# Extra identity products on TensorE in the first four steps of an attention loop

**Profiler page.** The page is one execution under the profiler, slowest core; times in us unless marked ns, Lnnn a source line. Parts: engine busy times, 40 slices in busy tenths (PEclk is TensorE's granted clock), DMA queues, the critical chain, the costliest instruction groups (busy, mean ns, idle before and its releaser), DMA issues. The chain is left out here.

```text
span 1724.1 us, 28491 instructions
## 1 busy us (share of the span) xinstructions
PE 1249.5 (72%) x9739; PEld 908.1 (53%) x9770; DVE 845.1 (49%) x1946; ACT 581.1 (34%) x1126; POOL 324.7 (19%) x320
## 2 busy tenths in 40 slices
PE   6699999710799999658934366664807799199997
PEld 6466666610455555336623245553706588167775
DVE  3546666440111111269979799998785111012221
ACT  0124343410222222122334488886646111011111
POOL 0101111027810000167400000000010720023332
PEclk9659999555899999868955555555555899699999
DMA  2410000071421111111111100000000332111110
GB/s 85 175 36 1 0 0 1 1 228 29 101 55 49 46 49 35 37 35 42 26 36 62 39 25 21 21 21 0 1 0 24 99 96 76 61 34 44 43 31 7
DMA packets 85805, 76.24 MB, mean 44 GB/s; under 512 B 28816, under 2 KB 77436, under 8 KB 85030
## 3 DMA queue, kind: packets, MB, share of 16 engines
q1 hardware_dynamic: 56620, 54.76, 10.6%
q0 software_dynamic: 21120, 14.30, 3.6%
q10 hardware_dynamic: 8000, 6.32, 1.4%
HBM read 42.98 MB, written 26.50 MB: 40 GB/s over the span
## 5 line engine op out<-in xcount | busy, mean ns | idle before, releaser
L867 DVE TENSOR_TENSOR m_hid<-m_p_a,m_silu 128x448 f32<-128x448 f32 x64 | 40.0, 625 | 303.9 <-ACT m_silu L854 303.9
L780 POOL DMA_INDIRECT expert_in<-m_xn_all,m_to_row x64 | 83.6, 1306 | 80.6 <-issue 80.6
L1917 PE MATMUL rb_p_h<-r_up,r_xt 96*128 (+1 forms) x256 | 93.7, 509 | 0.6 <-ACT r_xt L1939 0.6
L813 PE MATMUL m_p_y<-m_down,m_hid 128*112 128x192 f32 x512 | 87.3, 329 | 7.1 <-DVE m_hid L867 7.1
L1348 PE MATMUL q_p_r<-q_y_qk,q_x_b 128*128 128x512 bf16 x64 | 35.6, 556 | 75.7 <-ACT q_o_all L1319 56.3
L941 POOL DMA_INDIRECT q_got<-expert_out,from_row x64 | 83.6, 1306 | 24.8 <-issue 13.9
L813 PEld LDWEIGHTS m_p_y<-m_down,m_hid 128*112 128x112 f32 x512 | 82.3, 177 | 10.9 <-DVE m_hid L867 10.9
L1958 DVE SCALAR_TENSOR_TENSOR r_y<-rb_p_y,r_xin,r_kept 128x192 f32<-128x192 f32 x32 | 13.4, 418 | 137.3 <-PE rb_p_y L1927 137.3
L854 ACT ACTIVATE m_silu<-m_p_g 128x448 f32<-128x448 f32 x64 | 34.8, 544 | 129.5 <-PE m_p_g L828 129.5
L1751 PE MATMUL r_p_h<-r_xt_all,r_up 96*128 96x372 f32 x192 | 64.5, 494 | 10.1 <-DMA r_b_com<-in_b_down 10.1
L805 PE MATMUL m_p_x<-ident,m_xin 112*128 112x112 f32 x128 | 16.5, 274 | 73.2 <-DMA m_xin<-expert_in 73.2
(11 more groups left out here) (383 smaller groups left out, 3036.3 us busy)
## 6 DMA issues: line engine op xcount, KB each, us to landing
m_xin<-expert_in SPq DMA_DIRECT2D x16, 336.0 KB, 3.4
expert_out<-m_y ACTq DMA_DIRECT2D x16, 336.0 KB, 2.8
r_down<-in_down SPq DMA_DIRECT2D x9, 576.0 KB
expert_in<-a_zero SPq DMA_DIRECT2D x5, 1024.0 KB
q_y_qk<-q_i_qk SPq DMA_DIRECT2D x32, 144.0 KB, 2.0
q_i_qk<-q_y_qk SPq DMA_DIRECT2D x32, 144.0 KB, 2.0
m_up<-in_up SPq DMA_DIRECT2D x8, 512.0 KB, 9.9
routed_in<-a_blank SPq DMA_DIRECT2D x1, 3104.0 KB
```

Source lines behind the costliest of these rows:

```text
L780: pool.indirect_dma_start(out=g.xg[:, :], out_offset=bass.IndirectOffsetOnAxis(ap=to_row[:, k, s:s + 1], axis=0), in_=g.xn_all[:, s, :], i ...
L813: last = nc.tensor.matmul(p_y[0:TILE, t // 2, t % 2 * D:t % 2 * D + D], hid[:, (j - 1) % 2, f, t * TILE:t * TILE + TILE], down[:, (j - 1) ...
L867: nc.vector.tensor_tensor(hid[:, j % 2, f], p_a[:, f % 2, 0:SLOT], silu[:, f % 2], ALU.mult)\
L1917: last = nc.tensor.matmul(p_h[:, j % 2 * 2 + half, 0:HH], xt[0:KH + k, j % 2, k], one(up[0:KH + k, :, k], e_n)[:, half * HH:half * HH + HH ...
```

**Timings so far.**

- median of 3 runs: 1715.67 us (1715.62 to 1840.81)
- the profiled execution's own time: 1725.84 us
- its span: 1724.1 us
- mean granted TensorE clock: 0.767
- TensorE busy: 1249.5 us (72%)
- weight loads busy: 908.1 us (53%)
- VectorE busy: 845.1 us (49%)
- ScalarE busy: 581.1 us (34%)
- GpSimd busy: 324.7 us (19%)

**Computes.**

```python
def _L0_attn_ref(x, w_inp, b_inp, w_out, b_out, omega):   # x: layernorm(h), 32 x 93 x 192
    c = jnp.einsum('ble,eo->blo', x, w_inp[0]) + b_inp
    q, k, v = jnp.split(c, 3, axis=2)                      # 12 heads of 16
    ...
    qf = _rfm_softmax(q, omega, query=True)                # exp of projections on 16 features
    kf = _rfm_softmax(k, omega, query=False)
    ...
    rhs = jnp.cumsum(kf[..., None, :] * vl[..., :, None], axis=0)
    a = jnp.einsum('lbhdf,lbhf->lbhd', rhs, qf)
    denom = jnp.einsum('lbhf,lbhf->lbh', qf, jnp.cumsum(kf, axis=0))[..., None]
    a = a / (denom + EPS)
    ...
    return jnp.einsum('ble,eo->blo', a, w_out[0]) + b_out
```

**Change tried.** A new function writes products of the 128x128 identity with itself into a PSUM bank. In the steps that project sequences 0, 1, 2 and 3, TensorE runs 8, 10, 10 and 8 of them into `p_qk`, directly ahead of the projection, which then overwrites what they wrote there (each starts a new accumulation). The order of the projection's two waits is turned round: the one on VectorE (`s_arg`) now stands ahead of the extra products, the one on ScalarE's copy (`s_xnt`) behind them. In later steps, which lie in the loop proper or carry a larger number, only the order of the waits differs.

```diff
+FIRST_STEPS = (8, 10, 10, 8)
...
+def run_up(nc, g, bank, count):
+
+    for _ in range(count):
+        nc.tensor.matmul(bank[:, 0:128], g.ident[:], g.ident[:], start=True, stop=True)
...
                     if has(1):
                         m = at(base, j - 1)
+                        wait(te, s_arg, m)
+                        if isinstance(m, int) and m < len(FIRST_STEPS):
+                            run_up(nc, g, p_qk, FIRST_STEPS[m])
                         te.wait_ge(s_xnt, m + 1)
-                        wait(te, s_arg, m)
                         for t in range(2):
                             last = nc.tensor.matmul(p_qk[0:L, 0:NQK], xn_t[0:KH + t, (j - 1) % 2, t], w_feat[0:KH + t, t],
                                                     start=t == 0, stop=t == 1)
```

**Outcome.** The edit hardly moved the run time (-0.48%).

The changed kernel takes 1712.83 us, the median of 20 runs (1709.79 to 1717.70). The 20 runs of the kernel before have a median of 1840.36 us (1714.72 to 1846.22): six lie between 1714.72 and 1728.22 us (three up to 1715.67 us, three from 1726.84 us on), the other 14 between 1837.67 and 1846.22 us, and the ratio quoted here, 0.9952 (95% interval 0.9932 to 0.9973), is taken against the six alone. The profiled execution of the changed kernel took 1715.05 us, against 1725.84 us before.

The account below looks back on a forecast made before the run. TensorE at half clock was taken to bound the loop. Savings of 15 and 5.5 us less costs of 3.4 and 7 us gave 10 us less, 1705 us, moved to 1707 us for a possibly earlier rise; range 1697 to 1718 us.

Parts of the forecast that it names:

- An earlier rise, near 73 us: First attention loop: the extra products raise TensorE's clock in the first or second step, near 73 us instead of 127 us.
- The cost of the products: Ahead of the first projections: 8 x 0.48 - 0.46 = 3.4 us at half clock plus 28 x 0.25 = 7 us at full clock.
- The saving in the first attention stage: First attention loop: 15 us from 89 to 127 us plus 5.5 us earlier, less the products' cost; net 10 us less.
- the allowance of 5.5 us for the first steps: Loop from 70 to 89 us: 5.5 us saved by the higher clock, as waits on VectorE and ScalarE also count there.
- the 7 us put down for them: First steps of the loop: the 28 later products cost 0.25 us each at full clock, 7 us.
- the 15 us forecast for the steps from 89 to 127 us: Loop from 89 to 127 us: 38 us shrink by 6.70/11.10 at full clock, saving 15 us.
- the time before: Whole kernel: timed runs lie 10 us under the profiled one, perhaps because their clock rose a step or two earlier.
- 2 us were allowed for the difference: Whole kernel: forecast moved from 1705 to 1707 us, since an earlier rise in the timed runs would leave less to win.
- The forecast time: Whole kernel: 1707 us, range 1697 to 1718 us, with chance 0.92 of lying within 2%.
- The way to the slower side: First attention loop: clock rises no earlier or falls back; 36 products at half clock cost 16 us, about 1732 us.

**Why the prediction was right in its mechanism and wrong about the time it started from.**

The main cause of the measured time: eight products of the 128x128 identity ahead of the loop's first projection raise TensorE's granted clock from 0.50 to 1.00 (1.2 to 2.4 GHz) at 72.0 us, some 5 us into the loop, and it stays there to 287 us. In the kernel before it rose at 127 us in one profiled execution and not at all in another. With the eight products of the first step alone the kernel took 1704.32 us, with all 36 it takes 1712.83 us, and with only the order of the waits turned, and no products, it took 1715.01 to 1813.51 us.

- **An earlier rise, near 73 us: right.** It came at 72.0 us. Eight products in the fourth step alone moved it to 92.3 us (one run), so it follows the products and not the loop's start. Identity products of 8 columns, which held TensorE longer (6.04 us against 3.68 us in the first step), did not bring it: the clock stayed at 0.50 to 89.2 us, and two of four executions took over 1860 us.
- **The cost of the products: right, about a tenth too high.** They were put at 0.48 us each at half clock and 0.25 us at full clock; the first eight took 3.47 us (67.36 to 70.83 us), 0.43 us each, and ten later ones 2.34 us (74.68 to 77.02 us).
- **The saving in the first attention stage: sized too small.** Net, 10 us were forecast; the stage ends 14.3 us earlier. The term that was mis-sized is the allowance of 5.5 us for the first steps, between 70 and 89 us. From the first transposes to the first value products the loop took 22.34 us before (66.63 to 88.97), 18.10 us with the eight products alone (66.41 to 84.51). Their own 3.47 us, less the 0.46 us of idle time that they fill, stand inside the 18.10 us, so the higher clock saved about 7.3 us there. The 28 later products also cost less than the 7 us put down for them, 5.1 us between loop start and second value products. With the 15 us forecast for the steps from 89 to 127 us, 15 + 7.3 - 3.0 - 5.1 gives 14.2 us.
- **What was given back later.** Of the 14.2 us still ahead at the end of the quantised attention, 11.1 us reach the end of the span. The prediction had no term for this. In the last loop, whose code is unchanged, the clock rose at 1509 us, 14 us after its work began, against 7 us before. This is one execution against one: in the five other profiled executions, of the kernel before and of its variants, that rise came 5 to 12 us after the loop's start, and the 20 times of the changed kernel spread over 8 us.
- **The step that failed: the time before.** The sum mixed two executions. The stretch at half clock up to 127 us, which was to shrink, was read from an execution of 1725.84 us, and the gain was taken off 1715.67 us, the middle one of three times, with the 1840.81 us among them left out; 2 us were allowed for the difference. In fact the kernel before has no one time: the rise comes at 127 us in one execution and not at all in another, by a cause that no run shows. Of its 20 runs three lie at 1714.72 to 1715.67 us, three at 1726.84 to 1728.22 us and 14 at 1837.67 to 1846.22 us; of eight further runs one took 1719.50 and one 1779.09 us. One execution at 1843.23 us, when profiled, had the clock at 0.50 through the whole loop, every step 11.10 us long, and the stage 113.2 us longer than when the clock rose at 127 us. The steps agree: 26 steps of 11.10 us in place of 6.70 us are 114 us. So against the executions near 1840 us, of which the profiled one had no rise, the change is worth about 128 us (1840.36 - 1712.83), against those near 1727 us about 15 us, and against those near 1715.67 us, off which the sum was taken, under 3 us, where 9 were forecast (1715.67 - 1707).
- **The forecast time: in part luck.** The measured 1712.83 us lie near the 1707 us, and the ratio of 0.9952 (0.9932 to 0.9973) is the size that was forecast, 1707 against 1715.67 us. But that ratio is against all six lower times, half of them at 1715 and half at 1727 us; against the middle one of either half it would be 0.998 or 0.991. That the times at 1715 us come from a rise a step or two earlier, as the prediction supposed, stays open: none of these executions was profiled. With only the order of the waits turned, an execution of 1715.01 us had a mean granted clock of 0.776 and one of 1727.32 us 0.767, which fits it without telling the stage.
- **What the change does, beyond the sum:** the executions near 1840 us are gone. All 20 runs lie between 1709.79 and 1717.70 us, with a mean granted clock of 0.779 to 0.783, where the execution profiled without a rise had 0.701; one of the 20 was profiled, and it shows the early rise.
- **The way to the slower side: did not happen.** The way was that the clock does not rise earlier, or falls back, and all 36 products are paid at half clock, for about 1732 us. The clock neither stayed low nor fell back in the half-empty steps. It did not need the products of steps two to four for that: with the first eight alone it stayed at 1.00 to 290 us.

The Trainium skill, page "TensorE: Matmul & The Clock Gate", section "What's actually happening", says that "the default state is throttled, and activity releases the throttle". The trace agrees where the products run: half clock after 13.23 us of idle, full clock behind them. It does not agree in the kernel before, in the execution in which the clock never rose: there TensorE's records show it busy without a gap, 70.00 of 70.00 us, at 0.50, and the measurement decides.

What stays open: what decides, among the alike steps of the kernel before, in which one the clock rises, or that it rises in none; and what sets the fall at the loop's end. It came 5 us before the stage's last statistics with eight products and 17.6 us before them with 36, but without any products also 17.9 us before them (kernel before) and 8.4 us (order of the waits alone), so the number of products does not explain it.

**What to carry to other kernels.**

Read the granted clock of each stage before anything else: a loop can show TensorE busy nearly all the time and still run at half clock for 300 us, at 11.10 us a step in place of 6.70. A short burst of wide products at the head of such a loop (3.47 us here) can bring the rise; put it once, since the 28 further products only cost 5.1 us, and look whether the clock holds by itself. And where the times of a kernel lie in groups, find out what separates them before taking a sum off any one of them.

**What was not expected of the hardware.**

- The same kernel ran the same loop at half clock to its end in one execution (stage end 432.1 us) and at full clock from 127 us in another (318.9 us), with no visible difference before 127 us: 22.34 us from the first transposes to the first value products in both, then 11.10 us for each full step.
- The clock can fall back soon after a rise: with the narrow products it rose at 89.2 us and fell at 92.6 us, while more of them ran.
- It falls while the loop still works: at 287 us in the changed kernel, with TensorE busy 13.70 of the following 18.00 us. The kernel before did the same at 301 us (13.95 of 18.00 us).
- Identity products of 8 columns took 0.43 us each at half clock (6.04 us for 14), nearly as much as those of 128 columns (3.68 us for 8, 0.46 us each). While the narrow ones ran, weight loads were busy 5.00 of 5.00 us (80 to 85 us): that the weight load sets the pace fits this, but was not tried.
